# Row numbering of the DRAM tables, the source of the one-hot compares, and the order of the attention mask loads in a graph network on one core

## The edit

Rows of the internal tables (and of the input `x`, reordered on the host) are numbered by partition first, then by pair of tiles, then by half. A block's load or store becomes two transfers, each with one run of consecutive rows per partition: 4 rows for blocks of 4 pairs, 8 and 6 rows for blocks of 7. The row numbers in the index tables are translated on VectorE by `LaneRow.place`, eight dependent operations a call, five calls. `att_src` and the output keep the old numbering. In `degrees`, the numbers 0 to 391 that the one-hots are compared with are copied once into PSUM and read there. In `ate`, the loads of `neg` and `keep` stand one step later in SyncE's queue.

```diff
+def lane_rows(table, q, n=WPAIRS):
+    return table.rearrange("(p q g) d -> p q g d", g=2, p=P)[:, bass.ds(q, n), :, :]
+
+class LaneRow:
...
+    def place(self, V, link, row):
+        link(V.tensor_copy(self.whole[:], row))
+        link(V.tensor_scalar(self.high[:], self.whole[:], 7, None, ALU.logical_shift_right))
+        link(V.tensor_scalar(self.whole[:], self.whole[:], P - 1, None, ALU.bitwise_and))
+        link(V.tensor_copy(row, self.high[:]))
+        link(V.tensor_copy(self.low[:], self.whole[:]))
+        link(V.tensor_scalar(self.other[:], row, float(HALF), float(TILES - 1), ALU.is_ge, ALU.mult))
+        link(V.scalar_tensor_tensor(row, row, 2.0, self.other[:], ALU.mult, ALU.subtract))
+        link(V.scalar_tensor_tensor(row, self.low[:], float(TILES), row, ALU.mult, ALU.add))
...
# start: one call, [128, 392]; masks: two calls, [98, 512]; degrees: two calls, [128, 392]
+                lane_row.place(V, link, src_f[:])
...
# degrees
+        steps = pb("steps", [P, 512])
...
+                link(V.tensor_copy(steps[:, 0:TILES], iota[:]))
...
-                        V.tensor_tensor(hot_low[:, b], iota[:, 0:P].unsqueeze(1)...
+                        V.tensor_tensor(hot_low[:, b], steps[:, 0:P].unsqueeze(1)...
...
-                            V.tensor_tensor(hot_high[:, b, n], iota[:].unsqueeze(1)...
+                            V.tensor_tensor(hot_high[:, b, n], steps[:, 0:TILES].unsqueeze(1)...
...
# attention_edges
-                ring_pipeline(sp, [(0, load_index), (0, load_neg), (2, load_keep)], WSTEPS, peel=4)
+                ring_pipeline(sp, [(0, load_index), (1, load_neg), (3, load_keep)], WSTEPS, peel=4)
...
+def store_nodes(act, table, rows, q, sem, pairs=WPAIRS):      # the old store_rows: att_src and out
     for g in range(2):
         act.dma_start(node_rows(table, g, q, pairs), rows.rearrange("p (k g) c -> p k g c", g=2)[:, :, g, :]).then_inc(sem, 16)
+
+def two_parts(pairs):
+    return ((0, (pairs + 1) // 2), ((pairs + 1) // 2, pairs // 2))
+
+def store_rows(act, table, rows, q, sem, pairs=WPAIRS):       # all other tables
+    for k, n in two_parts(pairs):
+        act.dma_start(lane_rows(table, q + k, n), rows.rearrange("p (k g) c -> p k g c", g=2)[:, k:k + n, :, :]).then_inc(sem, 16)
+
+def load_rows(sp, rows, table, q, sem, pairs=WPAIRS):         # x in att and atn, x1 in end, x2 in cou
+    for k, n in two_parts(pairs):
+        sp.dma_start(rows[:, k:k + n, :, :], lane_rows(table, q + k, n)).then_inc(sem, 16)
```

More of the change, by code:

```diff
@@ L145, in node_rows, with __init__ @@
     return table.rearrange("(g q p) d -> g p q d", g=2, p=P)[g][:, bass.ds(q, n), :]
+def lane_rows(table, q, n=WPAIRS):
+    return table.rearrange("(p q g) d -> p q g d", g=2, p=P)[:, bass.ds(q, n), :, :]
+class LaneRow:
+    def __init__(self, sb, parts, size):
+        self.whole, self.high = sb("row_whole", [parts, size], I32), sb("row_high", [parts, size], I32)
+        self.low, self.other = sb("row_low", [parts, size]), sb("row_other", [parts, size])
+    def place(self, V, link, row):
[7 more added lines that the diff above has]
+        link(V.scalar_tensor_tensor(row, self.low[:], float(TILES), row, ALU.mult, ALU.add))
 PAD = ROWS - N
@@ L270, in start @@
         src_n = sb("src_n", [P, HALF * 2], I32)
+        lane_row = LaneRow(lambda n, s, dt=F32: sb(n, s, dt), P, HALF * 2)
         mid_i, mid_f = sb("mid_i", [D, 2], I32), sb("mid_f", [D, 2])
@@ L546, in masks @@
         keep = sb("keep", [r, EB])
+        lane_row = LaneRow(sb, r, EB)
         both = [sb("both0", [r, 3, EB], BF16), sb("both1", [r, 2, EB], BF16)]
@@ L621, in _ @@
                 link(V.tensor_scalar(slot[:], slot[:], -1.0, None, ALU.add))
+                lane_row.place(V, link, slot[:])
                 link(V.tensor_copy(rows[:, :, 5].bitcast(I32), slot[:]))
                 link(V.tensor_scalar(slot[:], key[0][:], SHIFT, None, ALU.add))
+                lane_row.place(V, link, slot[:])
                 link(V.tensor_copy(rows[:, :, PAYW - 1].bitcast(I32), slot[:]))
@@ L672, in degrees @@
         dis_s = sb("dis_s", [P, HALF, 2])
+        lane_row = LaneRow(sb, P, TILES)
         line_in, to_turn, turned = sems("deg_line_in"), sems("deg_to_turn"), sems("deg_turned")
@@ L727, in _ @@
                         tiles = bass.ds(i * HOTS + b * HOTB, HOTB)
-                        V.tensor_tensor(hot_low[:, b], iota[:, 0:P].unsqueeze(1).unsqueeze(1).broadcast_to([P, 2, HOTB, P]),
+                        V.tensor_tensor(hot_low[:, b], steps[:, 0:P].unsqueeze(1).unsqueeze(1).broadcast_to([P, 2, HOTB, P]),
                                         low[:, :, tiles].unsqueeze(3).broadcast_to([P, 2, HOTB, P]), ALU.is_equal).then_inc(low_made, 1)
                         for n in range(2):
-                            V.tensor_tensor(hot_high[:, b, n], iota[:].unsqueeze(1).broadcast_to([P, HOTB, TILES]),
+                            V.tensor_tensor(hot_high[:, b, n], steps[:, 0:TILES].unsqueeze(1).broadcast_to([P, HOTB, TILES]),
                                             high[:, n, tiles].unsqueeze(2).broadcast_to([P, HOTB, TILES]), ALU.is_equal).then_inc(hot, 1)
@@ L857, in _ @@
                 link(V.tensor_tensor(lo[:], lo[:], where[:, 0, :], ALU.add))
+                lane_row.place(V, link, lo[:])
                 link(V.tensor_copy(node_of[:], by_pair(lo[:])))
@@ L861, in _ @@
                 link(V.tensor_tensor(hi[:], end_slot[:], where[:, 1, :], ALU.add))
+                lane_row.place(V, link, hi[:])
                 link(V.tensor_copy(mem["slot_f"][:], by_pair(hi[:])))
@@ L1024, in load_x @@
                     sp.wait_ge(x_used, t.n())
-                    for g in range(2):
-                        sp.dma_start(x[:, t.h, :, g, :], node_rows(io["x"], g, t.s * WPAIRS)).then_inc(x_in[t.h], 16)
+                    load_rows(sp, x[:, t.h], io["x"], t.s * WPAIRS, x_in[t.h])
                 node_pipeline(sp, None, [(0, load_x, 0), (1, load_index, 0)], peel=2)
@@ L1087, in store @@
                     store_rows(act, mem["att_table"], rows[:, t.h], t.s * WPAIRS, stored[t.h])
-                    store_rows(act, mem["att_src"], srow[:, t.h], t.s * WPAIRS, stored[t.h])
+                    store_nodes(act, mem["att_src"], srow[:, t.h], t.s * WPAIRS, stored[t.h])
                 def store_pay(t, link):
@@ L1442, in gathers @@
         gather(pool, got[:, t.h, n, :], table, index[:, n]).then_inc(sems.pair(name + "_got")[t.h], 16)
-def store_rows(act, table, rows, q, sem, pairs=WPAIRS):
+def store_nodes(act, table, rows, q, sem, pairs=WPAIRS):
     for g in range(2):
         act.dma_start(node_rows(table, g, q, pairs), rows.rearrange("p (k g) c -> p k g c", g=2)[:, :, g, :]).then_inc(sem, 16)
+def two_parts(pairs):
[6 more added lines that the diff above has]
+        sp.dma_start(rows[:, k:k + n, :, :], lane_rows(table, q + k, n)).then_inc(sem, 16)
 def attention_nodes(nc, mem, sems):
@@ L2221, in load_x @@
                     sp.wait_ge(n_("summed"), t.n())
-                    for g in range(2):
-                        sp.dma_start(x1[:, t.h, :, g, :], node_rows(mem["x1"], g, t.s * DPAIRS, DPAIRS)).then_inc(x_in[t.h], 16)
+                    load_rows(sp, x1[:, t.h], mem["x1"], t.s * DPAIRS, x_in[t.h], DPAIRS)
                 pipe(sp, None, [(0, load_h, 0), (0, load_x, 0)])
@@ L2451, in load_x2 @@
                     sp.wait_ge(summed, t.n())
-                    for g in range(2):
-                        sp.dma_start(x2[:, t.h, :, g, :], node_rows(mem["x2"][:, 0:D], g, t.s * WPAIRS)).then_inc(x_in[t.h], 16)
+                    load_rows(sp, x2[:, t.h], mem["x2"][:, 0:D], t.s * WPAIRS, x_in[t.h])
                 node_pipeline(sp, None, [(0, lambda t, link: conv.load_index(sp, t), 0),
@@ L2663, in store @@
                     act.wait_ge(n_("y"), t.n())
-                    store_rows(act, mem["out"], y[:, t.h], t.s * WPAIRS, stored[t.h])
+                    store_nodes(act, mem["out"], y[:, t.h], t.s * WPAIRS, stored[t.h])
                 node_pipeline(act, None, [(0, store, 0)])
@@ L2713, in layout @@
                                np.zeros((ROWS, 1), np.float32)], 1)
-    a["x"] = np.concatenate([pads(PAD, D), g["x"]])
+    a["x"] = np.ascontiguousarray(np.concatenate([pads(PAD, D), g["x"]]).reshape(2, HALF, P, D).transpose(2, 1, 0, 3)).reshape(ROWS, D)
     rows = lambda v: np.ascontiguousarray(np.broadcast_to(v.reshape(1, -1), (P, v.size)))
```

## What the kernel has to compute

```python
edge_index = jnp.stack([src, dst])
deg = jnp.maximum(segment_sum(ones(dst.shape), dst, 50000), 1.0)
deg_isqrt = deg ** (-0.5)
h = relu(layernorm(x)); x = x + attention(h, edge_index, edge_attr_5, ...)      # 2 heads, softmax over each src
h = relu(layernorm(x)); x = x + pna(h, edge_attr_4, src, dst, ...)              # 4 layers: mean, max, min, std, var, sum by dst
h = relu(layernorm(x)); x = x + two_convs(h, edge_index, deg_isqrt, W1, W2)     # gather h[src], sum by dst
h = relu(layernorm(x)); x = x + conv(h, edge_index, edge_weight, weight, bias)  # gather (h @ W)[dst], sum by src
return x
```

## Baseline

| | |
|---|---|
| median of 3 runs | 10046.05 us (10045.99 to 10048.62) |
| profiled execution | 10054.14 us, span 10052.4 us |
| busy share of the span | PE 49%, weight loads 36%, DVE 61%, ACT 24%, POOL 56% |
| DMA | 944.78 MB, 94 GB/s over the span; 1516653 packets, 1136572 of them under 512 B |

### Profiler output for the unedited kernel

One profiled execution on the slowest core, in us unless ns is written; L12 is line 12 of the kernel. 1 busy time (PEld: TensorE's weight loads), 2 busy tenths in 40 slices (PEclk: granted clock), 3 DMA queues, 4 the chain that ended last, 5 costly groups with the idle time before them and its releaser, 6 DMA issues. The chain is left out here.

```text
span 10052.4 us, 135109 instructions
## 1 busy us (share of the span) xinstructions
PE 4880.9 (49%) x31837; PEld 3623.4 (36%) x31837; DVE 6149.7 (61%) x8926; ACT 2426.8 (24%) x8084; POOL 5637.1 (56%) x5492
## 2 busy tenths in 40 slices
PE   0555605875521288658856885688422244330000
PEld 0441103542210277447735773577212244210000
DVE  6548976877744488758876886688645466330011
ACT  0000002432210266335533552455100000000000
POOL 0777875547657655135603550455037676777777
PEclk9555555555655599889988998899655566555555
DMA  1660003448953444374437444644573355332222
GB/s 48 81 81 10 1 4 81 106 95 110 110 84 81 96 127 124 91 217 124 125 97 211 124 126 120 185 124 120 110 120 61 65 111 110 66 63 39 39 39 39
DMA packets 1516653, 944.78 MB, mean 94 GB/s; under 512 B 1136572, under 2 KB 1261336, under 8 KB 1515982
## 3 DMA queue, kind: packets, MB, share of 16 engines
q1 hardware_dynamic: 541266, 492.57, 17.5%
q0 software_dynamic: 175616, 187.21, 14.3%
q10 hardware_dynamic: 799680, 264.02, 11.1%
HBM read 673.69 MB, written 268.04 MB: 94 GB/s over the span
## 5 line engine op out<-in xcount | busy, mean ns | idle before, releaser
L133 POOL DMA_INDIRECT pne_z<-msg_table,pne_index x1176 | 1175.8, 1000 | 1752.9 <-DMA pne_index<-src_slots 1418.3
L1823 PE MATMUL pne_psH<-pne_w_agg,pne_agg 64*128 64x192 f32 x18816 | 1641.1, 329 | 336.7 <-ACT pne_agg L1874 236.7
L1823 PEld LDWEIGHTS pne_psH<-pne_w_agg,pne_agg 64*128 64x128 f32 x18816 | 1545.6, 189 | 536.8 <-issue 407.0
L1862 ACT ACTIVATE pne_scaled<-pne_psH,slot_scal 128x64 f32<-128x64 f32 x4704 | 1022.4, 395 | 79.3 <-PE pne_psH L1823 79.3
L133 POOL DMA_INDIRECT hid_raw<-x,hid_index x392 | 400.6, 1022 | 546.3 <-DMA hid_index<-src_slots 420.3
L133 POOL DMA_INDIRECT deg_got<-att_src,deg_index x392 | 599.9, 1530 | 144.8 <-issue 123.1
L133 POOL DMA_INDIRECT att_got<-pay_rows,att_index x392 | 387.9, 990 | 375.9 <-DMA att_index<-edge_of 239.6
L2653 DVE TENSOR_TENSOR fin_y<-fin_got,fin_dis_s 128x512 f32<-128x512 f32 x49 | 33.9, 692 | 909.4 <-DMA fin_x<-x,fin_slots 909.4
L133 POOL DMA_INDIRECT atn_got<-att_scan,atn_index x392 | 416.7, 1063 | 248.6 <-issue 130.4
L133 POOL DMA_INDIRECT ate_got<-att_table,ate_index x392 | 379.9, 969 | 302.8 <-DMA ate_index<-ate_rows 183.1
L133 POOL DMA_INDIRECT pne_z<-msg_nodes,pne_index x392 | 387.9, 990 | 286.2 <-DMA pne_index<-src_rows 174.9
(11 more groups left out here) (557 smaller groups left out, 12418.1 us busy)
## 6 DMA issues: line engine op xcount, KB each, us to landing
pne_line<-lines SPq DMA_DIRECT2D x784, 128.0 KB
pne_hT<-hT SPq DMA_DIRECT2D x392, 256.0 KB
pne_mask<-mask_dst SPq DMA_DIRECT2D x392, 192.0 KB
mix_hT<-hT SPq DMA_DIRECT2D x112, 448.0 KB, 3.4
pno_hT<-hT SPq DMA_DIRECT2D x84, 448.0 KB, 5.0
hT<-pno_hn ACTq DMA_DIRECT2D x84, 448.0 KB, 5.8
msg_table<-pno_msg_rows ACTq DMA_DIRECT2D x168, 224.0 KB, 5.0
att_scan<-ate_out ACTq DMA_DIRECT2D x98, 280.0 KB, 3.4
```

The costliest lines, as they stand in the source:

```text
L133: return pool.indirect_dma_start(out=out, out_offset=None, in_=table, in_offset=bass.IndirectOffsetOnAxis(ap=index, axis=0))
L1823: last = nc.tensor.matmul(psH[:, s, g, j, 0:W], agg[half, t.h, a, cols], w_agg[half, a, :], start=(a == 0), stop=(a == AGGS - 1))
L1862: last = S.activation(scaled[:, s, n, j, g, :], psH[:, s, g, j, c * D:(c + 1) * D], ACT.Copy, scale=scal[:, q, g, col])
```

## Forecast, written ahead of the run

GpSimd's gathers were taken to set the pace in most stages. The terms -33 (`deg`), -50 (`ate`), -88 (`atn`), -80 (`end`) and -10 (`pno`) sum to -261 us, so 9785 us, range 9700 to 9890 us.

## Timing with the edit

Change in run time: -2.4%.

The changed kernel takes 9803.35 us (median of 4 runs, 9802.03 to 9806.60) against 10047.33 us for the kernel before beside it. The ratio is 0.9755, 95% interval 0.9739 to 0.9772: 244 us, or 2.45%, faster. The forecast was 9785 us.

What follows compares the result with a forecast made beforehand.

Steps and rivals of the forecast that it cites:

- `ate`: Stage where gathers waited 183.1 us for their index behind mask loads; one step of slack frees part until VectorE limits: -50 us.
- `atn`: Attention's result at the nodes: 608 us against 495; with runs of 1 KB near GpSimd's gather pace, -88 us.
- `att`: Stage called near the undisturbed gather pace, 392 gathers in about 495 us; fatter packets give it almost nothing.
- the stretch with the three `pno`: Already at about 317 GB/s with full queues, so its three stretches gain little: -10 us together.
- `end`: All-DMA stage, share 1.16 at only 188 GB/s; at about 317 GB/s, 206 us become some 125: -80 us.
- `deg`: Degree counts: one compare operand in PSUM frees gathers, VectorE's 53.10 us wait goes; less 20 us for translations, net -33 us.
- the 20 us forecast: Cost of five row-number translations, estimated 4 us each; split as +12 us ahead of `att`, the rest within `deg`'s -45.
- `cou`: Stage whose gathers were called near the undisturbed pace; fatter packets give them almost nothing.
- The rival, that rows strided by partition slow every gather: 0.1 us on each of some 5,500 gathers, 550 us, giving about 10335 us; chance of slower by over 0.2%: 0.03.

## Looking back

### Why the prediction came out right, and which steps missed

The forecast was 9785 us, 261 us less; the kernel took 9803.35 us, 244 us less. That the two are so near is in part luck: `ate` gave 35 us and `atn` 8 us less than forecast, while 30 us came from stages from which about nothing was expected (-13.3 us in `att`, -16.3 us from `hid` to the end) and 4 us more than the forecast 10 from the stretch with the three `pno` (-14.0 us).

**The main cause is the stores of small rows.** `atn` (attention's result at the nodes) and `end`, two stages that load and store blocks of node rows, gave 159 of the 252 us of the profiled spans. In both, blocks of rows of 256 to 292 bytes were moved row by row, with the DMA engines at a share of 0.88 and 1.16 and only 109 and 188 GB/s. With runs of 1 KB and more per partition, `end` runs at 297 GB/s. The prediction read `end` from the share against the rate, beside a stage with as full queues at 317 GB/s, and `atn` from the undisturbed pace of the gathers (495 us for 392); its -88 and -80 us came out as -80.3 and -78.6 us. In the steady part of `atn`, GpSimd's wait for index loads fell from 61.6 to 2.1 us, so the gathers now follow one another without it; they did not reach 495 us but took 537 from first to last start, since a gather still took 1055 ns on average there (1063 before) and not 945 as in `sum`. With the new row numbering kept and each row moved by itself again, on another chip on which the kernel before takes 10020 us, the kernel took 10038 us, 18 us more, and `atn` and `end` took 694.9 and 219.4 us, with 110.6 us of index waits back in `atn`. With only the loads by single rows, it took 9807 us on the same chip, the stages 572.9 and 141.1 us, and the index waits 2.1 us. So the stores alone are worth 231 us, while the prediction counted loads and stores alike. Of the 231 us, 66 to 71 us in the two stages are not a gain over the kernel before: two kernels with the old numbering and all rows moved singly, on the same chip, were that much faster in the two stages. Against these two, the runs in the stores won 130 to 134 us there.

`pno` stores rows of 256 bytes, and their runs gained little: 21 us in three stretches, from the kernel with every row moved singly to that with only the loads so. Why is not settled by a run of its own. The traces show that in the kernel with every row moved singly a store of 224 KB in 256-byte rows landed in 5.1 us, and one of 227.5 KB in 260-byte rows in 9.4 us, but the traffic beside them was not the same. The Trainium skill, page "DMA: Bandwidth & Descriptors", section "How a descriptor splits into AXI transactions", says that a descriptor becomes transactions that start at 256-byte boundaries, and that one which starts off such a boundary also pays for the bytes before it. The page tells this of reads; if it held for stores, the two landing times would agree with it, but rows of 256 bytes in a pitch of 260 were not tried.

**`deg`: -46.2 us against -45.** The step was that in `deg` (the degree counts) VectorE's compares, with two operands in SBUF, hold up GpSimd's gathers, and that of the slower gathers only the 53.10 us in which VectorE waits for its roots is on the path. With the PSUM copy alone, the gathers fell from a mean of 1530 to 956 ns, the wide compare stayed (1781 and 1772 ns), and the kernel took 54 us less. The timeline fits a gather that waits for the compare under way and then takes its undisturbed 0.94 us: the extra 1.59 and 0.46 us of two gathers reach to within 0.04 us of the start of the next compare. Though the last gather starts 224 us earlier, no more than the wait was to be had, since VectorE's rearrangement ends the stage. The Trainium skill, page "GPSIMD Engine Reference", section "Key points", names contention between GpSimd and VectorE instructions with two SBUF inputs; by that, the trace agrees. The two translations of row numbers on this path took 7.1 us (1445.09 to 1448.66 and 1449.80 to 1453.37 us in the changed kernel), and `att` gathers 11.3 us later for the other three: 18 us against the 20 us forecast.

**`ate` is the step that failed: -15 us against -50.** The step was that 50 us of GpSimd's 183.1 us of waiting for its index lie on the path and go when the mask loads stand one step later, "until VectorE limits". Of the 183.1 us, 54.3 us were one wait ahead of the first gather, which the order of the loads does not touch, and most of the rest was slack: in 580 us of the steady part VectorE was busy 475.9 us (0.82) and TensorE 484.7 us (0.84), and VectorE waited only 24.3 us for gathered rows (33 us in the whole stage but for its first such wait). With the loads' order alone changed, the 24.3 us fell to 3.5 us, the stage by 16 us and the kernel by 13 us. With the scans of the numerators cut by 78 us in all, the stage lost 37 to 39 us, while VectorE's wait for gathered rows stayed (4.2 and 4.5 us): VectorE did bind, but not alone. With the cut TensorE is busy 0.91 of the stretch, and GpSimd, with its gaps between gathers, 0.94; which of them stops the gain is open. With the cut scans and the old order of the loads, the kernel took 18 us and the stage 13 us more than with the cut scans alone, not the 30 us or more that would have come if VectorE alone had set how much the order is worth.

**`att`, `hid`, `cou`: about 0 forecast, -13.3, -9.8 and -4.1 us measured.** `att` and the gathers of `cou` were called near the undisturbed pace of the gathers, with almost nothing to gain; `hid` was not named. `hid` kept its gain with all rows moved singly (540.7 us against 541.1 as changed and 550.9 before), so there it is not the size of the pieces but the numbering; its 392 gathers went from 1022 to 997 ns on average, 10 us in all, and why is open. For `att` the kernels with the old numbering took 542.9 to 546.5 us, the two with the new one and single-row loads 538.3 and 539.2 us, and the three with loads in runs 528.5 to 534.5 us: numbering and runs may each have a part, but the spread within the last group is as large as the steps. For `cou` the kernels with the new numbering spread from 546.1 to 551.4 us, so no cause can be told there.

**The rival, that rows strided by partition slow every gather, did not come.** The gathers of `sum` took 944 ns on average against 945, where the rival needed 100 ns more. The stride does cost where rows are moved singly: it then made `atn` 54 to 57 us longer than the old numbering.

### What to carry to other kernels

Compare a stretch's DMA share with its rate: here, full queues at 109 and 188 GB/s beside another full stretch at 317 GB/s came from small pieces, and it was their stores that cost. Renumbering the tables so that a partition's rows follow one another, and storing them as runs, paid 159 us in two stages; renumbering without the runs made them slower. Of a wait, count only what the engines that set the pace themselves waited: 53 us of a gather phase that became 224 us shorter, and some 16 us of an index wait of 183 us. Where VectorE compares from SBUF next to GpSimd's gathers, try a copy of one operand in PSUM: here the compares took no longer (1781 and 1772 ns) and the gathers were freed.

### What the runs showed of the hardware that was not expected

- Single-row loads of 256 bytes cost almost nothing: `end` took 141.1 us with them, and 136.0, 136.7 and 136.1 us without, on other chips. With single-row stores of 260 bytes as well, it took 219.4 us. Loads of 260-byte rows and stores of 256-byte rows were not tried in this stage.
- The order of addresses matters once pieces are small: with every row loaded and stored singly, stores of 292 and 260 bytes among them, neighbouring partitions 392 rows apart gave 694.9 us for `atn`, neighbouring partitions one row apart 637.7 and 640.7 us. With single-row loads and stores in runs, 392 rows apart gave 572.9 us.
- The same code differed by chip in its DMA-bound stages above all: `atn` 654.3 us on one, 637.7 and 640.7 us on another, and `end` 214.6 against 205.8 and 207.3 us, while `ate` took 685.1 and 684.2 us. These are single profiles, one on the first chip and two on the second; the whole kernel before took 10046 to 10058 us on the first (4 runs) and 10008 to 10030 us on the second (19 runs).
- VectorE's compare was not slowed by the gathers it held up: 1781 ns with the gathers at 1.40 and 2.53 us, 1777 ns with them at 0.94 us. In the two gathers worked out above, it was the gather that gave way, for what was left of the compare under way.
